# Batched residual projection on one core: the second product as seven block products (Strassen) from the third batch on, and adapter half rows in a ring of six

### What is the reference?

```python
# x [8, 256, 1024], weight [16, 1024, 1024], W [1024, 1024], Wr [8, 1024], A [8, 16, 1024], B [8, 1024, 16], float32
y = x + jnp.einsum('bij,bkj->bik', x, weight[adapter_ids])          # stage 1
base = jnp.einsum('btd,od->bto', y, W)                              # stage 2
logits = jnp.einsum('btd,ed->bte', y, Wr) + 5.0 * one_hot(language_ids, 8)[:, None, :]
topw, topi = jax.lax.top_k(logits, 2)
gates = jnp.sum(one_hot(topi, 8) * softmax(topw)[..., None], axis=-2)
h = jnp.einsum('btd,erd->bter', y, A)
out = y + base + 2.0 * jnp.einsum('bter,bte,eor->bto', h, gates, B)
```

### What does the change do?

From the third batch on, stage 2 is written as Strassen's product in Winograd's form: y is cut into 2 x 2 blocks (128 tokens by 512), the matrix into 2 x 2 blocks (512 by 580 columns), and seven block products P1 to P7 replace eight. Sums of blocks of the matrix (T1 to T4) are built once on VectorE and split; sums of blocks of y (S1 to S4) are built in every batch. Products that several outputs share stay in PSUM, and ScalarE copies intermediate sums to the output tile (`snapshot`), to which VectorE adds the rest at the end (`finish`). The first two batches keep the eight block products (`stage2_plain`). Matmuls of stage 2 go in runs of 290 columns; the columns of the matrix are turned so that A and Wr come first. The adapter's rows are loaded in halves of 256 KB into a ring of six, each split in place. In the first three batches stage 1 uses three 256-column matmuls instead of one of 512 and one of 256. All loops over batches are unrolled; x, the sums and y share memory, and stores go from SyncE's queue.

```diff
+TURN = OUT_N[0]
+AR = ER + NE
+H = ROW // 2
+Q = H // 2
+KC = K // 2
+HK = KC * P
+RING = 6
 XP = 4
-AH = 2
-HIGH_RES = 2
-LOW_RES = 4
 COLD = 8
-WARM = 6
-WARM_R = 5
-FIRST = 4
+WARM = 4
...
+B11, B21, B22, T1, T2, T3, T4 = range(7)
+B12 = T4
+PLAIN = 2
+A11, A12, A22 = range(3)
+S2, S3, S1, S4 = range(4)
+A21 = S4
+CD, CX, CC, CB = 0, 2, 4, 6
+PRODUCTS = ["P1", "P2", "P6", "P7", "P4", "P5", "P3"]
+SNAPS = ["s1", "u2", "u3", "p5"]
...
+            def load_a(b, a_id, m):
+                g = b * 2 * OT + m
+                if g >= RING:
+                    sp.wait_ge(half_done, g - RING + 1)
+                at = slice(m % 2 * HK, (m % 2 + 1) * HK)
+                sp.dma_start(a_raw[:, g % RING, 1, :], w_adapt[a_id, m // 2, :, at]).then_inc(a_in[g % RING], 16)
...
+            def load_t(k):
+                load_half(w_raw[T1][:, k, 1, :], k, 1, t_in[k])
+                load_half(w_raw[T3][:, k, 1, :], k + KC, 1, t_in[k])
+                load_half(w_raw[T2][:, k, 1, :], k, 0, t_in[k])
+            def load_t4():
+                sp.wait_ge(plain_done, PLAIN * 4)
+                for k in range(KC):
+                    load_half(w_raw[T4][:, k, 1, :], k + KC, 0, t4_in[k])
...
+        def banks(b):
+            return [at + run for at in ((CC, CX, CD, CB) if b < PLAIN else (CD, CB, CC, CX)) for run in range(2)]
+        def wait_bank(engine, b, bank):
+            if b >= 0:
+                wait_evac(engine, b, banks(b).index(bank))
...
+        def result(b, piece):
+            skip = AR if piece % 4 == 0 else 0
+            return banks(b)[piece], slice(skip, Q), piece // 4, slice((piece % 4) * Q + skip, (piece % 4 + 1) * Q)
...
+            def high_a21(b):
+                act.wait_ge(half_done, (b + 1) * 2 * OT)
+                act.wait_ge(y_sum, (b + 1) * OT)
+                nc.scalar.copy(s_hl[:, A21, 0], y_of(0, 1)).then_inc(a21_high, 1)
+            def high_s(b, s):
+                act.wait_ge(s_sum, (b - PLAIN) * 4 + {S1: 1, S3: 2, S2: 3, S4: 4}[s])
+                nc.scalar.copy(s_hl[:, s, 0], y_of(*S_AT[s])).then_inc(s_high, 1)
+            def snapshot(b, name, run):
+                after, bank, t, col = {"s1": ("P1", CX, 0, 0), "u2": ("P6", CX, 0, H),
+                                       "u3": ("P7", CX, 1, 0), "p5": ("P5", CB, 1, H)}[name]
+                act.wait_ge(product, products_by(b, after, run))
+                act.wait_ge(stored[t], 32 * b)
+                col += run * Q
+                nc.scalar.copy(out_sb[:, t, col:col + Q], ps[:, bank + run, 0:Q]).then_inc(snap, 1)
...
+            def plain_results(b):
+                for piece in range(8):
+                    bank, cols, t, to = result(b, piece)
+                    if b > 0:
+                        act.wait_ge(stored[t], 32 * b)
+                    act.wait_ge(lora_done, b * 8 + piece + 1)
+                    nc.scalar.copy(out_sb[:, t, to], ps[:, bank, cols]).then_inc(evac_plain, 1)
...
+            def stage2_plain(b):
+                high_a21(b)
+                if b == 0:
+                    for k in range(5, K):
+                        high_w(k)
+                    high_b()
+                else:
+                    for k in range(KC):
+                        high_t(T1, k)
                 weight_of_second(b, 0)
+                for m in range(RING):
+                    high_a(b + 1, m)
                 high_hgT(b, 0)
-                if not last:
-                    high_a(b + 1, HL - 1)
                 weight_of_second(b, 1)
+                for i in range(XP - 1):
+                    high_x(b + 1, i)
+                high_x(b + 1, XP - 1)
                 high_hgT(b, 1)
-                if not last:
-                    high_x(b + 1)
-                result(b, 0)
-                result(b, 1)
+                if b == 1:
+                    for k in range(KC):
+                        high_t(T2, k)
+                plain_results(b)
...
+            def stage2(b):
+                more = b + 1 < NB
+                snapshot(b, "s1", 0)
+                snapshot(b, "s1", 1)
+                for s in (S2, S3, S1, S4):
+                    high_s(b, s)
+                snapshot(b, "u2", 0)
+                weight_of_second(b, 0)
+                snapshot(b, "u2", 1)
+                if more:
+                    high_a(b + 1, 0)
+                    high_a(b + 1, 1)
+                snapshot(b, "u3", 0)
+                if more:
+                    high_a(b + 1, 2)
+                    high_a(b + 1, 3)
+                snapshot(b, "u3", 1)
+                high_hgT(b, 0)
+                if more:
+                    high_x(b + 1, S2)
+                    high_x(b + 1, S3)
+                weight_of_second(b, 1)
+                if more:
+                    high_a(b + 1, 4)
+                    high_a(b + 1, 5)
+                snapshot(b, "p5", 0)
+                snapshot(b, "p5", 1)
+                if more:
+                    high_x(b + 1, S1)
+                high_hgT(b, 1)
+                if more:
+                    high_x(b + 1, S4)
...
+            def sum_t(k):
+                t1, t2, t3 = (w_raw[op][:, k, 1, :] for op in (T1, T2, T3))
+                dve.wait_ge(t_in[k], 80)
+                dve.wait_ge(t_diag, 2 * k + 1)
+                nc.vector.tensor_tensor(t3, t3, t1, ALU.subtract).then_inc(t_sum, 1)
+                dve.wait_ge(t_sum, 3 * k + 1)
+                nc.vector.tensor_tensor(t1, t1, t2, ALU.subtract).then_inc(t_sum, 1)
+                dve.wait_ge(t_sum, 3 * k + 2)
+                nc.vector.tensor_tensor(t2, t3, t2, ALU.add).then_inc(t_sum, 1)
+            def sum_t4(k):
+                dve.wait_ge(t4_in[k], 16)
+                dve.wait_ge(t4_diag, min(k + 1, 2))
+                dve.wait_ge(t_sum, 3 * k + 3)
+                t4 = w_raw[T4][:, k, 1, :]
+                nc.vector.tensor_tensor(t4, t4, w_raw[T2][:, k, 1, :], ALU.subtract).then_inc(t4_sum, 1)
...
+            def sums_of_y(b):
+                a11, a12, a21, a22 = y_of(0, 0), y_of(1, 0), y_of(0, 1), y_of(1, 1)
+                n = (b - PLAIN) * 4
+                dve.wait_ge(y_split, (b + 1) * OT)
+                nc.vector.tensor_tensor(a22, a21, a22, ALU.add).then_inc(s_sum, 1)
+                dve.wait_ge(s_sum, n + 1)
+                nc.vector.tensor_tensor(a21, a11, a21, ALU.subtract).then_inc(s_sum, 1)
+                dve.wait_ge(s_sum, n + 2)
+                nc.vector.tensor_tensor(a11, a22, a11, ALU.subtract).then_inc(s_sum, 1)
+                dve.wait_ge(s_sum, n + 3)
+                nc.vector.tensor_tensor(a12, a12, a11, ALU.subtract).then_inc(s_sum, 1)
+            def low_s(b, s):
+                dve.wait_ge(s_high, (b - PLAIN) * 4 + s + 1)
+                low(s_hl[:, s, 1], y_of(*S_AT[s]), s_hl[:, s, 0]).then_inc(s_split, 1)
...
+            def finish(b, piece):
+                bank, cols, t, to = result(b, piece)
+                dve.wait_ge(lora_done, b * 8 + piece + 1)
+                nc.vector.tensor_tensor(out_sb[:, t, to], ps[:, bank, cols], out_sb[:, t, to],
+                                        ALU.add).then_inc(evac, 1)
...
             def stage1(b):
-                first = isinstance(b, int) and b == 0
                 for o in range(OT):
+                    bank = ps[:, CD + o % 2, :]
                     if o >= 2:
                         pe.wait_ge(y_sum, b * OT + o - 1)
+                    else:
+                        wait_bank(pe, b - 1, CD + o)
                     for k in range(K):
-                        if first and o == 0:
-                            if k % (K // FIRST) == 0:
-                                pe.wait_ge(a_first_split, k // (K // FIRST) + 1)
-                        elif k % (K // AH) == 0:
-                            pe.wait_ge(a_split, (b * OT + o - 1) * AH + k // (K // AH) + 1)
+                        g = b * 2 * OT + 2 * o + k // KC
+                        if k % KC == 0:
+                            pe.wait_ge(a_split, g + 1)
                         if o == 0 and k % (K // XP) == 0:
                             pe.wait_ge(x_split, b * XP + k // (K // XP) + 1)
-                        ko = slice(k * P, (k + 1) * P)
-                        nc.tensor.matmul(acc1[:, o % 2, :], a_hl[:, o % HL, 0, ko],
-                                         x_hl[:, k, :, :].rearrange("p h n -> p (h n)"),
-                                         start=(k == 0), stop=False)
-                        last = nc.tensor.matmul(acc1[:, o % 2, 0:TOK], a_hl[:, o % HL, 1, ko],
-                                                x_hl[:, k, 0, :], start=False, stop=(k == K - 1))
-                    last.then_inc(s1_done, 1)
...
+                        ko = slice(k % KC * P, (k % KC + 1) * P)
+                        a_h, a_l = a_hl[:, g % RING, 0, ko], a_hl[:, g % RING, 1, ko]
+                        if b <= PLAIN:
+                            nc.tensor.matmul(bank[:, 0:TOK], a_h, x_hl[:, k, 0, :], start=(k == 0), stop=False)
```

(224 more changed lines are left out.)

460 lines of the change are left out of this document (256 added, 204 removed).

### What does the profiler show before the change?

How to read it: one execution, slowest core, us unless ns; L and a number is a source line. 1 busy time by engine, 2 the same in 40 slices (tenths; PEclk the granted TensorE clock), 3 DMA queues, 4 the chain that set the end, 5 groups by cost and what they waited for, 6 DMA issues and landing times.

```text
span 420.7 us, 6947 instructions
## 1 busy us (share of the span) xinstructions
PE 415.1 (99%) x2355; PEld 386.2 (92%) x2355; DVE 222.8 (53%) x590; ACT 150.4 (36%) x316; POOL 7.1 (2%) x16
## 2 busy tenths in 40 slices
PE   7999999999999999999999999999999999999996
PEld 3889998899989999899998999889998899988996
DVE  4999738434385344752447615565256553375130
ACT  5766345131542125430343404423144231441002
POOL 0032000000000000000000000000000000000000
PEclk9999999999999999999999999999999999999999
DMA  7977944171241612515134241344324251300002
GB/s 256 333 264 267 338 146 141 60 249 48 106 153 56 240 50 100 199 44 206 50 144 155 80 169 54 146 149 121 128 100 149 100 189 60 128 21 0 0 0 100
DMA packets 20314, 55.74 MB, mean 132 GB/s; under 512 B 2384, under 2 KB 4944, under 8 KB 20304
## 3 DMA queue, kind: packets, MB, share of 16 engines
q1 hardware_dynamic: 15120, 46.18, 31.7%
q10 hardware_dynamic: 5184, 9.44, 5.9%
HBM read 47.22 MB, written 8.39 MB: 132 GB/s over the span
## 4 chain that ended last, share of the span: by engine, by line
PE 97%; DMA 1%; ACTq 0%; ACT 0%; DVE 0%; issue 0%
PE acc L469 48%; PE acc L457 29%; PE acc L460 14%; PE acc L486 5%; DMA x_raw<-xT 1%; PE acc L479 0%; ACTq L303 0%; ACT out_sb L280 0%; DVE x_hl L325 0%; ACT x_hl L227 0%; DVE a_hl L339 0%; ACTq L284 0%
## 5 line engine op out<-in xcount | busy, mean ns | idle before, releaser
L457 PE MATMUL acc<-x_hl,a_hl 128*128 128x512 f32 x512 | 181.3, 399 | 0.8 <-DVE a_hl L339 0.8
L469 PE MATMUL acc<-w_hl,y_h 128*128 128x384 f32 (+1 forms) x768 | 178.2, 340 | 0.0
L460 PE MATMUL acc<-x_hl,a_hl 128*128 128x256 f32 x512 | 143.8, 281 | 0.0
L469 PEld LDWEIGHTS acc<-w_hl,y_h 128*128 128x128 f32 x768 | 136.8, 188 | 1.0
L457 PEld LDWEIGHTS acc<-x_hl,a_hl 128*128 128x128 f32 x512 | 96.2, 188 | 24.8 <-DVE a_hl L339 1.2
L469 PE MATMUL acc<-w_hl,y_l 128*128 128x384 f32 (+1 forms) x384 | 109.0, 338 | 0.0
L460 PEld LDWEIGHTS acc<-x_hl,a_hl 128*128 128x128 f32 x512 | 96.7, 189 | 0.0
L236 ACT CAST a_hl<-a_raw 128x512 fp32r<-128x512 f32 x126 | 70.8, 619 | 45.8 <-PE acc L460 41.5
L332 DVE TENSOR_TENSOR a_hl<-a_raw,a_hl 128x512 fp32r<-128x512 f32 x126 | 80.5, 689 | 2.9 <-ACT a_hl L236 2.3
L469 PEld LDWEIGHTS acc<-w_hl,y_l 128*128 128x128 f32 x384 | 70.6, 188 | 0.0
L353 DVE TENSOR_TENSOR y_tmp<-acc,x_raw 128x256 f32<-128x256 f32 x64 | 27.1, 424 | 69.3 <-PE acc L460 69.2
(11 more groups left out here) (40 smaller groups left out, 123.1 us busy)
## 6 DMA issues: line engine op xcount, KB each, us to landing
a_raw<-w_adapt SPq DMA_DIRECT2D x63, 512.0 KB, 4.0
x_raw<-xT SPq DMA_DIRECT2D x28, 256.0 KB, 4.7
out<-out_sb ACTq DMA_DIRECT2D x16, 320.0 KB, 2.2
res_raw<-w_res SPq DMA_DIRECT2D x8, 580.0 KB, 6.7
out<-out_sb ACTq DMA_DIRECT2D x16, 192.0 KB, 1.9
x_raw<-xT ACTq DMA_DIRECT2D x4, 256.0 KB, 4.1
a_raw<-w_adapt SPq DMA_DIRECT2D x4, 128.0 KB, 4.6
out_sb<-b_lora SPq DMA_DIRECT2D x1, 512.0 KB, 4.7
```

The source lines that it names most:

```text
L457: nc.tensor.matmul(acc1[:, o % 2, :], a_hl[:, o % HL, 0, ko], x_hl[:, k, :, :].rearrange("p h n -> p (h n)"), start=(k == 0), stop=False)
L460: last = nc.tensor.matmul(acc1[:, o % 2, 0:TOK], a_hl[:, o % HL, 1, ko], x_hl[:, k, 0, :], start=False, stop=(k == K - 1))
L469: last = nc.tensor.matmul(acc2[:, t, s, 0:SEG_N[s]], y[:, k, tok], w_hl[:, k, h, SEG_AT[s]:SEG_AT[s] + SEG_N[s]], start=(k == 0 and y is y ...
```

### How fast was the old version?

| | us |
|---|---|
| median of 3 runs (lowest to highest) | 422.97 (422.05 to 423.7) |
| the profiled execution's own time | 422.58 |
| its span in the profile | 420.7 |
| TensorE busy | 415.1 (99% of the span) |
| VectorE busy | 222.8 (53%) |
| ScalarE busy | 150.4 (36%) |
| DMA, mean over the span | 132 GB/s |

### What happened to the run time?

New time over old: 1.0548, so slower.

The kernel got slower: 445.75 us median (445.12 to 447.5) beside 423.09 (422.05 to 423.7) for the kernel before, four runs of each, a ratio of 1.0548, 95% interval 1.0529 to 1.0566. The profiled execution took 447.5 us, with a span of 445.7.

What follows compares the result with a forecast made beforehand. The prediction took TensorE's columns to bound the kernel: 422.97 us less 19.1 saved, plus 9.5 for plain batches, end, start and narrow adapter matmuls, about 413 us. It predicted 412 us, from 405 to 420, with faster at 0.88.

Steps and rivals of the forecast that it cites:

- whatever the change takes off TensorE's columns comes off the end, unless TensorE then waits: Whole kernel: TensorE, busy 99% of the span, sets the time, so fewer columns shorten the run unless it waits.
- The saving: Stage 2, six Strassen batches: seven products replace a 25.4 us projection with 22.3 us, saving 3.2 us each, 19.1 in all.
- 22.3 were forecast by columns: Stage 2: seven products are 48,720 columns, at 0.457 ns a column 22.3 us a batch.
- the evictions by VectorE at the end: End of the kernel: eight evictions by VectorE add 1 us.
- the 2 to 3 us forecast for the 154-column ones: Adapter matmuls of 154 columns, narrower than any float32r matmul in the rows: 2 to 3 us added in total.
- Two splits of wide matmuls: Stage 1's split 512-column matmul and the plain product's runs of 290: claimed to cost nothing at the column pace.
- The strongest rival: All six Strassen batches: TensorE waits 3.4 us each for y's first block sum, giving 433 us; slower overall had 0.06.
- What comes back in the plain batches: Stage 2 of both plain batches: waits at the adapter part and evictions, 5 us including the T4 loads' delay.
- the T4 loads' delay: Delay from loading T4: included in the 5 us put back for the plain batches, with no size of its own.
- the forecast waits: Both plain batches: after the second transpose the adapter part waits for a cast and a subtraction, about 0.8 us each.
- the evictions in the second: Second plain batch: four T2 casts and five evictions precede the bank the next stage 1 wants, about 4 us.
- The start: Start of the kernel: 1 us added to the time.

### Why was the prediction wrong?

The prediction was 412 us, faster; the kernel took 445.75. It counted columns rightly and failed at the step "whatever the change takes off TensorE's columns comes off the end, unless TensorE then waits": it looked for these waits in stage 2 only. For the splitting of operands that feeds stage 1, and for VectorE's work of building T, its sum has no term.

**The main cause: stage 1 no longer feeds TensorE, 24.4 us over eight batches (205.3 us against 180.9).** Two things that the change brought hold up the splitting of the adapter's rows; with both taken back, 14.8 of the 24.4 us went, and 7.1 us more in stage 2 of the first three batches (profiled executions).

- ScalarE's order. Before, it cast the next adapter rows and then y of the tile. After, it casts y first. VectorE makes the sum that y needs and then must wait for the cast of the adapter half behind it: 0.89 us idle in each tile, a step of 3.27 us where TensorE needs 2.81. The Trainium skill, PSUM — Partial Sum Buffer, section "Engine vs sequencer instructions", says that the queues of ScalarE and VectorE are strict FIFO, so each runs its instructions in the order of its program. The trace agrees: ScalarE waits 1.83 us for y, and only then casts the adapter halves. With those casts put first and nothing else changed, the kernel took 434.1 us instead of 445.75, and stage 1 of the last three batches returned to 22.6 us. The loads were the same in that run, and the chain round the loop holds none, so late loads are not what held these batches back. They can cost, though: with four loads of adapter halves put ahead of the store in SyncE's queue, the half behind the store went out 5 us after the one ahead of it, and the kernel took 454.97 us.
- VectorE's work on T. Twelve sums, four more for T4 and sixteen splits stand in its program in the first three batches. The first six sums hold the gates of the first batch: TensorE stands 3.42 us, the granted clock behind that is 0.52, and the 12 matmuls there take 3.12 us instead of 1.82. With VectorE's sums and splits of T left out (the products with T then lack their sums and low halves) the kernel took 434.5 us, and TensorE stood 0.68 us at that place. With both edits it took 425.44 us, which brings back 20.3 of the 22.7 us that it had lost.

**The saving was mis-sized.** Forecast were 3.2 us for each of six batches, 19.1 us. Stage 2 with its adapter part fell from 28.4 to 25.9 us: 2.5 us, 2.0 in the last batch (the evictions by VectorE at the end, put at 1 us, cost 0.5), and in the third only 0.4 (2.3 with the casts first, 2.5 with no T on VectorE). The products take 22.8 us where 22.3 were forecast by columns: a 290-column matmul starts 0.134 us after the one before it, where 0.457 ns a column gives 0.1325. The adapter matmuls take 3.1 us instead of 2.8; over eight batches that is the 2 to 3 us forecast for the 154-column ones. Two splits of wide matmuls were put at nothing. Three of 256 columns for a pair of 512 and 256 cost 0.4 us in stage 1 of each of the first three batches (23.0 us instead of 22.6 where nothing else waits), and the runs of 290 in the plain product 0.5 us in each of two batches (25.9 instead of 25.4). The strongest rival, TensorE waiting 3.4 us in every batch for the sums of y's blocks, did not happen: the first two products cover them, and the 96 matmuls of P1, P2, P6 and P7 run through without a gap (12.9 us).

**What comes back in the plain batches** was put at 5 us with the T4 loads' delay. Stage 2 of these batches is 7.8 and 4.3 us longer. Of the 7.8, 3.9 went when VectorE's work on T was left out. In the rest are the forecast waits, twice 0.68 us a batch for the split of the transposed h (forecast: 0.8 once), and 1.45 us for the evictions in the second, where about 4 were forecast. The T4 loads' delay fell into stage 1 of the third batch, below.

**The start** was put at 1 us. The first matmul came 0.6 us later, but TensorE had idled 4.37 us between the shorter warm-up and that matmul, and then ran at the lower clock of its two, 1.2 GHz (granted clock 0.50 from 9.83 to 14.48 us). The chain after (start us, us, what):

```profile
14.25 0.21 PE ps L763
...
15.14 0.12 PE ps L763
```

A 256-column matmul takes 0.21 us up to 14.5 us, and 0.12 from then on: 22 matmuls, 2 us. That need not be 2 us of the whole. With the casts first and no T on VectorE, 18 more warm-up matmuls kept the clock at 1.00 there, and the second batch began only 0.5 us earlier in the trace. The medians fell by 2.35 us, of which the traces show 1.9 in the third batch, where nothing was changed: how much of it is due to the start stays open.

**What is left without these three** is nothing: with the casts first, no T on VectorE and a longer warm-up the kernel took 423.09 us, 1.001 of the kernel before (0.9986 to 1.0033). The product's gain in stage 2 of the six batches, 14.7 us, is then spent on stage 1 of the first and third batch (2.7 and 2.9 us longer than before), stage 2 of the two plain batches (3.3 and 4.4), and small pieces. Since that kernel leaves out VectorE's part of T, one that keeps it would have to find another place for it; the kernel that keeps T and only casts first is still slower than before, 434.1 us. In the third batch of the kernel after the chain leads from the store and the four T4 loads to the adapter half behind them (SyncE's issues, then 4.7 us to landing):

```profile
136.37 0.45 SPq L260
136.86 0.75 SPq L232
137.65 1.30 SPq L232
140.09 4.69 DMA a_raw<-w_adapt
144.80 0.63 ACT a_hl L355
```

L260 stores and L232 loads T4; stage 1 began at 135.1 us, and TensorE stood 2.73 us in it. With the three edits the same pieces are in the chain, and TensorE stood 2.10 us. No run moved the T4 loads, so this share is read from the chain and not shown by a run; so is the first batch's, where the chain leads through an adapter half that takes 5.5 us from issue to landing and VectorE's splits of the matrix, and TensorE stood 1.30 us.

### What carries over to other kernels?

When TensorE is busy 99% of the time, a shorter product pays only if the engines that feed it keep their slack in every stage, also in the ones that the product does not touch: work out VectorE's and ScalarE's step per tile from their program order (what each waits for, in sequence), not from their busy shares of 53% and 36%. Put the work whose input is already there ahead of the work that must wait for another engine: the same casts in the other order were worth 11.65 us. And weigh a one-off preparation against the batches that share it: here six batches gain 14.7 us in stage 2 at best, and VectorE's part of the preparation alone cost 11.25 us (8.7 once the casts stood first).

### What did the runs show of the hardware?

Three 256-column matmuls in a row and a pair of 512 and 256 keep nearly the same pace by columns: 0.36 us for 3 x 256 (0.12 each) and 0.353 for the pair, which is 23.0 and 22.6 us a stage. Adapter matmuls of 154 columns cost little: 24 matmuls with six of these took 3.08 us (239.61 to 242.69), 0.27 over 6,144 columns at 0.457 ns; most of that is in the six narrow ones, which take 0.11 us each where 154 columns at that pace are 0.07. The price of a stall is more than its length: after the 3.42 us in the first batch the granted clock was 0.52 from 62.20 to 65.33 us, and 12 matmuls took 1.3 us more. The stands of 1.72 and 2.73 us in stage 1 of the second and third batch were followed by 3.41 us each at 0.50; as TensorE was busy in them, that is about 1.7 us of its work lost each time (an estimate: half of 3.41).
